# A fused attention and channel-mix kernel: the row maxima turned by VectorE and ordered through DRAM, the causal mask added by one matmul

## The edit

The mask: one bf16 matmul with `of_query` and `of_key` (64 contraction rows, rows 2r and 2r+1 making one key's bound) takes the place of two with `halves` and `future`. The maxima: VectorE transposes `nsplit` in blocks of 32x32 into `nmax_t` (now 128 partitions), a DMA stores that to DRAM (`max_rows`), and two DMAs bring it into rows 62 and 63 of `qa` in order. TensorE's transpose and its turn of a PSUM bank go. The maxima of group s+1 now stand right after B1 in the step. In step s the SyncE queue stores the maxima of s+1, issues four row DMAs of group s+3, waits for the store, loads the maxima, and issues the other four; before, it loaded the maxima of s+1 and then waited for the second pass of group s to issue all eight row DMAs of group s+4.

```diff
@@ -26,7 +25,7 @@
 
 
 FIRST = ("B1", "B0", "A1", "C", "A0")
-STEP = ("B1", "p0", "av0", "p2", "B0", "av1", "p4", "max", "A1", "turn", "C", "p6", "project", "unit",
+STEP = ("B1", "max", "p0", "av0", "p2", "B0", "av1", "p4", "A1", "turn", "C", "p6", "project", "unit",
         "av3", "av2", "p8", "A0")
 
 
@@ -47,13 +46,11 @@
         for what in STEP:
             if what[0] == "p" and what[1:].isdigit() and s < NN:
                 uses += [("p2", s, int(what[1:])), ("p2", s, int(what[1:]) + 1)]
-            elif what == "max" and s + 1 < NN:
-                uses += [("max", s + 1)]
             elif what == "unit" and unit_of(s) is not None:
                 uses += [("unit", unit_of(s))]
             elif what in ("turn", "project") and batch_of(s) is not None:
                 uses += [(what, batch_of(s))]
-    return [("max", 0)] + uses
+    return uses
 
 
 def attention_block(nc, x, x_t, w_q, w_k, w_v, w_out, w_ffn, mu_r, mu_k, rope_cos, rope_sin, eye,
@@ -67,6 +64,7 @@
 
     out_rows = out.rearrange("(n b) (i p) d -> n p (b i) d", b=2, p=128)
     q_rows = nc.dram_tensor("q_rows", (B, 2, 128, T), f32, kind="Internal").ap()
+    max_rows = nc.dram_tensor("max_rows", (2, 32, 4, 32), f32, kind="Internal").ap()
     k_rows = nc.dram_tensor("k_rows", (B, 3, 128, T), f32, kind="Internal").ap()
 
     ctx = ExitStack()
@@ -78,8 +76,10 @@
             return ctx.enter_context(nc.semaphore(name))
 
         ident = sb("ident", [128, 128])
-        halves = sb("halves", [128, 2, 128], bf16)
-        future = sb("future", [128, 2, 128], bf16)
+
+
+        of_query = sb("of_query", [128, 128], bf16)
+        of_key = sb("of_key", [128, 128], bf16)
         cos = sb("cos", [128, T])
         sin = sb("sin", [128, T])
         w_in = sb("w_in", [128, 2, 2, 128])
@@ -114,7 +114,7 @@
         probs = sb("probs", [128, 2, 10, 512])
         nmax = sb("nmax", [128, 2, 4, 16])
         nsplit = sb("nsplit", [128, 2, 32])
-        nmax_t = sb("nmax_t", [32, 2, 128], f32r)
+        nmax_t = sb("nmax_t", [128, 2, 32])
         o_raw = sb("o_raw", [128, T])
         den_inv = sb("den_inv", [128, 32])
         o_tok = sb("o_tok", [128, NB, 2, 8, HD])
@@ -162,6 +161,10 @@
         turn_of = {use: i for i, use in enumerate(single_uses())}
         use_at = list(turn_of)
 
+        last_sum = turn_of["project", B - 1] % 3
+        ps_x1t = [single[(last_sum + 1) % 3], single[(last_sum + 2) % 3]]
+        ps_fv = [single[last_sum], ps_av]
+
         def turns(eng, turn, lead):
 
             first = 1 if lead < 3 else 0
@@ -211,10 +214,10 @@
             sp.dma_start(xt[:, 1, :], x_t[:, T:2 * T]).then_inc(xt_ld[1], 16)
             sp.dma_start(ident[:, :], eye).then_inc(S["consts_in"], 16)
 
-            def load(n):
+            def load(n, halves_of_heads=(0, 1)):
 
                 bb, cc = n // NG, n % NG
-                for a in range(2):
+                for a in halves_of_heads:
                     def rows(parts, first):
                         return parts[bb, first:first + 2].rearrange("r (d h) t -> (r d) (h t)", d=HD)[
                             :, (G * cc + 2 * a) * T:(G * cc + 2 * a + 2) * T]
@@ -259,20 +262,30 @@
             load(3)
 
             for s in range(-1, NN):
-                maxed, far = s + 1, s + 4
+                maxed, far = s + 1, s + 3
                 if maxed < NN:
+
                     cc = maxed % NG
                     sp.wait_ge(S["max_kept"], maxed + 1)
-                    for a in range(2):
-                        sp.dma_start(qa[64 * a + KS:64 * a + KM, cc, :].bitcast(f32).rearrange("k (x q) -> k x q", q=128),
-                                     nmax_t[16 * a:16 * a + 16, maxed % 2, :].bitcast(f32)).then_inc(max_ld[cc], 16)
-                if s >= 0 and far < NN:
-                    if s == 0:
+                    if maxed >= 2:
+                        sp.wait_ge(max_ld[(maxed - 2) % NG], MAXIMA * ((maxed - 2) // NG + 1))
+                    sp.dma_start(max_rows[maxed % 2].rearrange("j g q -> g j q"),
+                                 nmax_t[:, maxed % 2, :]).then_inc(S["max_out"], 16)
+                if s >= 1 and far < NN:
+                    if s == 1:
                         for u in range(2):
                             for half in range(2):
                                 sp.wait_ge(parked[u][half], PARKED[u] * (B // 2))
                     sp.wait_ge(S["p2_ready"], 10 * (far - NG + 1))
-                    load(far)
+                    load(far, (0,))
+                if maxed < NN:
+                    sp.wait_ge(S["max_out"], 16 * (maxed + 1))
+                    for a in range(2):
+                        sp.dma_start(qa[64 * a + KS:64 * a + KM, cc, :].bitcast(f32),
+                                     max_rows[maxed % 2, 16 * a:16 * a + 16].rearrange("(k x) g q -> k (x g q)", k=2)
+                                     ).then_inc(max_ld[cc], 16)
+                if s >= 1 and far < NN:
+                    load(far, (1,))
                 if s >= 0:
                     late(s)
 
@@ -309,7 +322,7 @@
             for m in mul_of:
                 pe.wait_ge(m, B)
             pe.wait_ge(S["v_ready"], B)
-            pe.wait_ge(S["masks"], 2)
+            pe.wait_ge(S["masks"], 8)
             pe.wait_ge(S["consts_in"], 16)
 
             def take(*use):
@@ -320,19 +333,17 @@
                     if what == "p2":
                         pe.wait_ge(S["exp_done"], 10 * n + tile[0] + 1)
                     else:
-                        name = {"max": "max_kept", "unit": "unit_kept", "turn": "ot_ready", "project": "z_ready"}[what]
+                        name = {"unit": "unit_kept", "turn": "ot_ready", "project": "z_ready"}[what]
                         pe.wait_ge(S[name], n + 1)
                 return single[i % 3]
 
-            def causal(bank, a, to):
+            def causal(a, to):
 
                 rows = slice(64 * a, 64 * a + 64)
-                for k in range(2):
-                    mask = future[rows, k, :]
-                    if len(to.shape) == 3:
-                        mask = mask.unsqueeze(1).to_broadcast((64, 2, 128))
-                    mm = pe.matmul(to, halves[rows, k, :], mask, start=False, stop=(k == 1), skip_group_check=True)
-                return mm
+                keys = of_key[rows, :]
+                if len(to.shape) == 3:
+                    keys = keys.unsqueeze(1).to_broadcast((64, 2, 128))
+                return pe.matmul(to, of_query[rows, :], keys, start=False, stop=True, skip_group_check=True)
 
             def first_pass(n, use):
 
@@ -352,28 +363,23 @@
                     for a in range(2):
                         tile(a, int(use[1]), 3, 0, True)
                     for a in range(2):
-                        mm = causal(banks, a, banks[:, 512 * a + 384:512 * a + 512])
+                        mm = causal(a, banks[:, 512 * a + 384:512 * a + 512])
                 elif use[0] == "B":
                     for a in range(2):
                         tile(a, int(use[1]), 2, 128, True)
                     for a in range(2):
                         tile(a, int(use[1]), 0, 0, False)
                     for a in range(2):
-                        mm = causal(banks, a, banks[:, 512 * a:512 * a + 512].rearrange(
+                        mm = causal(a, banks[:, 512 * a:512 * a + 512].rearrange(
                             "p (k q) -> p k q", q=128)[:, 0:4:3])
                 else:
                     for b in range(2):
                         for a in range(2):
                             tile(a, b, 1, 256 * b, b == 0)
                     for a in range(2):
-                        mm = causal(banks, a, banks[:, 512 * a:512 * a + 512].rearrange(
+                        mm = causal(a, banks[:, 512 * a:512 * a + 512].rearrange(
                             "p (b k q) -> p b k q", b=2, k=2)[:, :, 1])
                 mm.then_inc(S["pair_full"], 1)
-
-            def maxima(n):
-                bank = take("max", n)
-                pe.wait_ge(S["ns_ready"], n + 1)
-                pe.transpose(bank[0:32, 0:128], nsplit[:, n % 2, :], ident[:, :]).then_inc(S["max_ps"], 1)
 
             def second_pass(n, t):
 
@@ -673,10 +676,10 @@
                 dve.tensor_reduce(of_block[:, :, 2], of_block[:, :, 4:16:4], AX.X, ALU.min).then_inc(S["ns_merged"], 1)
 
             def maxima(n):
-                dve.wait_ge(S["max_ps"], n + 1)
-                if n >= 2:
-                    dve.wait_ge(max_ld[(n - 2) % NG], MAXIMA * ((n - 2) // NG + 1))
-                dve.tensor_copy(nmax_t[:, n % 2, :], bank_of("max", n)[0:32, 0:128]).then_inc(S["max_kept"], 1)
+
+                dve.wait_ge(S["ns_ready"], n + 1)
+                after(dve, S["max_out"], 16 * (n - 1))
+                dve.transpose(nmax_t[:, n % 2, :], nsplit[:, n % 2, :]).then_inc(S["max_kept"], 1)
 
             def unit(w):
                 bank = bank_of("unit", w)
@@ -840,17 +843,21 @@
 
```

(26 more changed lines are left out.)

## The computation

```python
# x: (8, 512, 128) float32; 16 heads, head dim 8
qkv = einsum('bti,oi->bto', x, W_qkv)            # rope on q and k
scores = einsum('bhqd,bhkd->bhqk', q, k) / sqrt(8)
scores = where(tril(ones(T, T)), scores, -inf)
o = einsum('bhqk,bhkd->bhqd', softmax(scores), v)
x = layernorm(x + einsum('bti,oi->bto', o, W_out))
x_prev = shift x by one token
xr, xk = mu_r * x + (1 - mu_r) * x_prev, mu_k * x + (1 - mu_k) * x_prev
x = layernorm(x + sigmoid(xr @ W_r.T) * (square(relu(xk @ W_k.T)) @ W_v.T))
```

## Baseline

| | |
|---|---|
| median of 3 runs | 391.69 us (389.93 to 396.19) |
| profiled execution | 393.15 us, span 391.4 us, mean granted clock 0.928 |
| PE busy | 339.7 us (87%) |
| DVE busy | 309.1 us (79%) |
| ACT busy | 235.5 us (60%) |
| POOL busy | 164.9 us (42%) |

### One profiled run, no edit

The page is one execution under the profiler, slowest core; times in us unless marked ns, Lnnn a source line. Parts: engine busy times, 40 slices in busy tenths (PEclk is TensorE's granted clock), DMA queues, the critical chain, the costliest instruction groups (busy, mean ns, idle before and its releaser), DMA issues.

```text
span 391.4 us, 8969 instructions
## 1 busy us (share of the span) xinstructions
PE 339.7 (87%) x3184; PEld 196.0 (50%) x3184; DVE 309.1 (79%) x486; ACT 235.5 (60%) x432; POOL 164.9 (42%) x284
## 2 busy tenths in 40 slices
PE   5977969999999999999999999999999884977710
PEld 2533535555556555555556555655555433644600
DVE  2886898688888988888989888898888325499974
ACT  2332313476767777677777676777767763655533
POOL 8554621334433443343433443334333330466633
PEclk9998985699999999999999999999999996599975
DMA  4599990223433232322432333233240100000007
GB/s 147 180 277 334 322 313 26 60 61 89 107 76 84 62 83 70 94 63 64 103 83 60 85 91 77 58 86 78 69 103 5 31 0 2 1 0 0 3 0 215
DMA packets 25850, 35.83 MB, mean 92 GB/s; under 512 B 5328, under 2 KB 15312, under 8 KB 25808
## 3 DMA queue, kind: packets, MB, share of 16 engines
q1 hardware_dynamic: 25808, 35.28, 31.9%
HBM read 22.15 MB, written 12.58 MB: 89 GB/s over the span
## 4 chain that ended last, share of the span: by engine, by line
PE 68%; DVE 11%; issue 6%; SPq 4%; DMA 3%; ACT 3%; POOL 2%; DVEq 1%; POOLq 0%; ACTq 0%
PE ps_av L425 20%; PE single L387 16%; PE pair L348 12%; PE pair L334 7%; PE single L451 2%; DVE nmax L652 2%; PE single L434 2%; PE pair L298 2%; PE single L376 2%; DMA sin<-in_rope_sin 2%; PE single L441 1%; DMA xt<-in_x_t 1%; PE single L496 1%; DVE x L737 1%; DVE rot_b L648 1%
## 5 line engine op out<-in xcount | busy, mean ns | idle before, releaser
L553 ACT ACTIVATE probs<-single 128x512 f32<-128x512 f32 x320 | 173.5, 597 | 76.6 <-PE single L387 74.9
L652 DVE TENSOR_REDUCE nmax<-pair 128x8 f32<-128x1024 f32 (+2 forms) x160 | 190.5, 1221 | 30.3 <-PE pair L334 29.9
L892 POOL TENSOR_SCALAR_AFFINE_SELECT probs<-probs 128x512 f32<-128x512 f32 x128 | 80.0, 637 | 151.3 <-ACT probs L553 151.2
L387 PE MATMUL single<-qa,ka 64*128 64x384 f32 (+3 forms) x512 | 87.7, 374 | 2.2 <-ACT probs L553 1.4
L425 PE MATMUL ps_av<-probs,vs 128*32 128x512 f32 (+3 forms) x1024 | 89.5, 445 | 0.1
L387 PEld LDWEIGHTS single<-qa,ka 64*128 64x128 f32 x512 | 48.4, 190 | 64.3 <-ACT probs L553 55.6
L348 PE MATMUL pair<-ka,qa 62*128 62x512 f32 (+3 forms) x512 | 74.5, 356 | 5.0 <-DVE nmax L652 2.6
L334 PE MATMUL pair<-future,halves 64*128 64x256 bf16 (+1 forms) x640 | 59.9, 263 | 0.0
L348 PEld LDWEIGHTS pair<-ka,qa 62*128 62x128 f32 x512 | 46.4, 195 | 15.1 <-issue 6.0
L298 PE MATMUL pair<-xt,wqk_t 128*128 128x512 f32 x64 | 32.5, 655 | 9.9 <-DMA xt<-in_x_t 9.9
L425 PEld LDWEIGHTS ps_av<-probs,vs 128*32 128x32 f32 x1024 | 22.3, 108 | 20.3 <-issue 15.2
(11 more groups left out here) (73 smaller groups left out, 309.4 us busy)
## 6 DMA issues: line engine op xcount, KB each, us to landing
ka<-k_rows SPq DMA_DIRECT2D x128, 64.0 KB, 2.6
qa<-q_rows SPq DMA_DIRECT2D x128, 64.0 KB, 2.7
q_rows<-split SPq DMA_DIRECT2D x8, 512.0 KB, 4.1
k_rows<-split SPq DMA_DIRECT2D x8, 512.0 KB, 4.2
xt<-in_x_t SPq DMA_DIRECT2D x8, 256.0 KB, 4.9
k_rows<-split SPq DMA_DIRECT2D x8, 256.0 KB, 4.7
z_all<-in_x SPq DMA_DIRECT2D x8, 256.0 KB, 3.0
out<-z_all SPq DMA_DIRECT2D x4, 512.0 KB, 4.3
```

The lines of the kernel that those rows point to most:

```text
L387: return pe.matmul(bank_of("p2", n, t)[:, at:at + T - 128 * j], ka[rows, cc, tok + 128 * j:tok + 128 * j + 128], qa[rows, cc, tok + 128 * ...
L553: act.activation(probs[:, n % 2, t, :], bank_of("p2", n, t)[:, :], ACT.Exp, scale=SCALE).then_inc(S["exp_done"], 1)
L652: return dve.tensor_reduce(dst, src, AX.X, ALU.max, negate=True)
L892: pool.affine_select(out=view, in_=view, compare_op=ALU.is_ge, fill=0.0, base=0, pattern=[[0, view.shape[1]], [1, 128]], channel_multiplie ...
```

## Forecast, written ahead of the run

The prediction took a latency loop from B1 to B1 through the maxima's store and the row loads to bound the kernel: 28 x 1.4 = 39 us lost, some 3 regained, 391.7 + 36 = 428 us, between 404 and 448.

## Timing with the edit

New time over old: 1.1059, so slower.

The changed kernel takes 432.62 us (median of 4 runs, 432.1 to 433.45), against 392.12 us for the kernel before in the same comparison: a ratio of 1.1059, 95% interval 1.1011 to 1.1106, so 10.6% slower. The profiled execution has a span of 430.0 us at a mean granted clock of 0.895 (0.928 before).

The account below looks back on a forecast made before the run.

Parts of the forecast that it names:

- The loop: From one B1 to the next, first pass waiting on row loads issued behind the maxima store: 9.3 us, above both engines' 7.0.
- The terms of the loop: B1 0.65, reduction 1.22, transpose 0.2, store 2.3, maxima issues 0.9, three row issues at 0.46, row landing 2.6: 9.3 us.
- The clock: TensorE, idle a quarter of each step, may be granted a lower clock, making the time longer still; no size given.
- The worth of the mask: On TensorE, half the causal-mask matmuls go, 0.94 us a group, and the transpose, 0.28, leaving about 6.9 us.
- 366 us without the loop: Other side: DMAs land much sooner, loop under 7 us, VectorE's 7.0 us sets the step; faster by over 2%, chance 0.12.
- The sum: Whole kernel: 28 loaded groups lose 39 us, some 3 us come back, so 391.7 + 36 = 428 us.

## Afterwards

### Why the prediction was right

**The loop, right, and the main cause of the 10.6%.** The prediction said that the first pass of group s+3 would wait for row loads issued only behind the maxima of s+1, which themselves wait for the reduction of B1 (the first piece of the scores) of s+2, so that each step would last 9.3 us by its sum, 9.4 in its time, instead of 8.0. The changed kernel's trace shows 9.50 us a step over the 28 steps that load rows, with TensorE idle 42.9 us in front of the first pass for a row load of q. With the row loads put back where they were, alone, and transpose, DRAM and mask kept, the kernel took 388.99 us against 432.62. With all eight issued ahead of the wait for the maxima it took 383.95, and with all eight behind the maxima loads 469.67. The same loads, placed at three points of one queue's program, span 86 us. The maxima's way through DRAM costs nothing like this in itself. Not tried was the loop's other end, the transpose set ahead of B1's reduction in VectorE's program; in the step that begins at 222.87 us its input was complete at 223.76, just after that reduction began.

**The terms of the loop, partly lucky.** B1 to store was put at 0.65 + 1.22 + 0.2 = 2.07 us; plain steps measure 2.11 (222.87 to 224.98). For the store 2.3 us was put. It lands 1.93 us after its issue begins where the queue waits for it, but here it is hidden: the store's own issue and the four row issues take 2.48 us and set that part. The two maxima loads take 0.6 us, not 0.9, and three more row issues 1.29 in the median step, with 1.38 put. From the start of the last row issue to B1 the median is 2.51, with 2.6 put. That makes 2.11 + 2.48 + 0.6 + 1.29 + 2.51 = 9.0 us, and steps without a disturbance do take 8.95 to 9.0. So the prediction's 9.3 was 0.3 too long for an undisturbed step, and the mean of 9.50 holds half a microsecond of disturbance that was not in the sum: long row issues, some of 1.39 us instead of 0.42, which add 0.31 us a step, and steps in which VectorE is held by the layer norm's statistics or TensorE runs at its lower clock. The two errors cancel, and that the sum came so near the mean is in part luck. Long issues occur in the kernel before as well, 1.58 us at 162.64 for one; there no wait of TensorE for rows shows.

The Trainium skill, "DMA: Bandwidth & Descriptors", section "Anatomy of one DMA", gives a fixed cost of about 2.0 us for a DMA issued by GpSimd, most of it the receipt of the write. These DMAs are issued by SyncE, and 1.93 us for a 16 KB store is of the same size. The Trainium skill, "DMA: Bandwidth & Descriptors", section "Rules for kernel authors", says that spreading DMAs over issuing engines saves only issue time. Here issue time lies in the loop: from the start of the store's issue to that of the last row load 4.37 us pass in the median step, taken up by issues and the gaps between them. Whether a second issuing engine would shorten it was not tried.

**The clock, right as a direction.** The prediction named a lower granted clock as a way to a longer time. The windows of the changed kernel show it behind one of its longest waits (start and end us, length; busy us of TensorE's matmuls, its weight loads, VectorE, ScalarE, GpSimd; granted clock, DMA share, GB/s):

```profile
211.00:213.40 2.40, 0.00 (x0) 0.00 (x0) 0.97 (x1) 0.43 (x1) 1.28 (x4) 1.00 0.22 56
213.40:216.00 2.60, 2.54 (x16) 1.05 (x16) 1.34 (x2) 1.01 (x2) 0.00 (x0) 0.52 0.00 0
```

TensorE does nothing for 2.85 us (210.61 to 213.46, the windows hold 2.4 of them) and then runs its next 2.6 us at 0.52 of full speed, near the lower of its two levels (1.2 GHz). B1 takes 0.77 us at that clock against 0.51. The window of 165 us has a mean of 0.92 where it was 1.00. In five of the 28 steps B1 is so lengthened, to 0.67 to 0.80 us, and 2.4 to 2.5 us pass from B1 to the store instead of 2.11: an estimated 2 us in all, by this way. The Trainium skill, "TensorE: Matmul & The Clock Gate", section "HAM oscillation — how this bites in real kernels", describes a kernel in which the wait for a DMA lets the clock fall and the next burst of matmuls starts at the lower one, in every round. The trace agrees with the order of events, but not that every wait does it: after 2.75 us of idleness (325.80 to 328.55) B1 took 0.50 us.

**Why a shorter loop gave less than its issue time.** With the last four row loads put ahead of the maxima loads, the issue time fell by 0.50 us a step, 14 us in all, and the kernel only from 432.6 to 427.6 us. The last row load then landed later, 2.70 us from the start of its issue to B1 instead of 2.51, and three steps instead of one took 11.0 us, in which TensorE's and VectorE's own work was longer than the loop.

**The worth of the mask, wrong.** The prediction took the mask matmuls' busy time, halved it, and had TensorE save 0.94 us a group, and with its transpose gone 1.1 us (0.94 and 0.28 make 1.22), which would have meant 366 us without the loop. That step failed twice. The removed matmuls were worth 0.42 us a group in the chain of waits (0.95 to 0.53). Their busy time holds time in which other matmuls run as well: in the kernel before, three of them take 0.39 us from 200.46 us on, and the second pass's next matmul starts at 200.61. And of this 0.42 the second pass took 0.22 back. The mask alone took the kernel from 391.7 to 386.9 us, 0.15 us a group, and leaving out every mask matmul only to 383.35 (a ratio of 0.9814 where the mask alone had 0.9871). TensorE was busy for 164.5 of 165 us before and with the new mask alone, and still the step did not shrink with its work. What took the rest back stays open. In the forecast this weighed little, since it rested on the loop; but without the loop, with the row loads put back, the kernel took 389 us and not 366.

**The sum.** 28 steps x (9.50 - 7.98) = 43 us. The measured 40.5 leave 2 us won elsewhere, a remainder that was not measured by itself. The prediction had 39 and 3.

### What to carry to other kernels

When a change moves a prefetch in a queue's program, write down what now stands ahead of it and follow that back: if it ends at work that the prefetch itself feeds, the step gets a latency of its own, here issue, landing, matmul and reduction in series, and no engine's busy share shows it. Each issue on a queue counts in such a loop (0.46 us for each row load with its gap), and so does a late landing, while the same DMAs issued ahead of the waited event cost nothing. Value a removed matmul by its share in the chain, not by its busy time or mean duration, and take even that as the most it can give (0.42 us here, of which 0.15 came), and ask what the next engine will do with the time.

### What the runs showed of the hardware

- In a quarter of the steps one row issue of the SyncE queue took 1.0 to 1.5 us longer than the usual 0.42 (1.39 at 209.61 us after, 1.58 at 162.64 us before). The traces don't say why.
- A row load of q landed in 2.5 us (median) where four row loads were issued, then the two maxima loads, then four, and in 2.7 where all eight were issued in one run, ahead of the maxima loads or behind them.
- VectorE's transpose of 128x32 float32 took 0.20 us from SBUF to SBUF, the copy of 32x128 out of PSUM that it replaced 0.28.
- A 16 KB store to DRAM in pieces of 128 bytes took 1.93 us to land, less than the row loads of 64 KB (2.5 us). Its reading back in rows of 4 KB took 0.6 us to issue for the two loads; their landing is on no line.
